# Graph attention in two layers: the stores of the exponentials on SP's queue instead of ACT's

## The diff under test

`keep`, which issues the store of a stored group, moves from ACT's program to SP's. On ACT it stood two groups behind the exponentials. On SP, step n of the loop first waits for the low part of group n and stores it, and then issues the transposing load of group n + 6; before, step n issued the load of group n. The waits of the load itself (`wait_slot`, the stores of its sources) are the same.

```diff
+EARLY = 6
@@ layer1, block.sync
+            def keep(n):
+
+                b, at, half = GROUPS[n]
+                sp.wait_ge(s_low, TURN[n] + 1)
+                rows = es_dram[pair_of(b, at)].rearrange("(t p) c -> p t c", p=P)
+                sp.dma_start(rows[:, half * GJ:(half + 1) * GJ, :],
+                             whole[:, n % ER, :].rearrange("p (t c) -> p t c", t=GJ)).then_inc(s_kept[n % ER], 16)
...
             for n in range(len(GROUPS)):
                 b, q = n // NG, n % NG
-                if not is_direct(n):
-                    load_mirrored(n)
+                if is_stored(n):
+                    keep(n)
+                if n + EARLY < len(GROUPS) and not is_direct(n + EARLY):
+                    load_mirrored(n + EARLY)
@@ layer1, block.scalar
-            def keep(n):
-
-                b, at, half = GROUPS[n]
-                act.wait_ge(s_low, TURN[n] + 1)
-                rows = es_dram[pair_of(b, at)].rearrange("(t p) c -> p t c", p=P)
-                act.dma_start(rows[:, half * GJ:(half + 1) * GJ, :],
-                              whole[:, n % ER, :].rearrange("p (t c) -> p t c", t=GJ)).then_inc(s_kept[n % ER], 16)
...
                 if is_direct(n):
                     make_exps(n)
-                if n >= 2 and is_stored(n - 2):
-                    keep(n - 2)
```

## The computation

```python
def _L1_gnn_ref(x, adj, beta):
    norm2 = jnp.linalg.norm(x, axis=1, keepdims=True)
    cos = beta[0] * (x @ x.T) / (norm2 @ norm2.T + 1e-07)
    masked = cos + (1.0 - adj) * -1000000000.0
    P = jax.nn.softmax(masked, axis=1)
    return P @ x

x = _layernorm(x + _L0_gnn_ref(x, ..., adj, ...), axis=-1)
x = _layernorm(x + _L1_gnn_ref(x, adj, beta), axis=-1)
```

## Where the time went without the edit

| what | value |
|---|---|
| time, median of 3 runs | 2486.04 us (2474.36 to 2497.02) |
| profiled execution, its own time | 2478.49 us |
| its span | 2476.7 us |
| busy share of PE, DVE, ACT | 88%, 87%, 58% |
| stores of the exponentials | 240, 512 KB each, 3.5 us from issue to landing (median) |
| 1500 to 1600 us: DVE busy, DMA share | 93.41 us, 0.63 |
| 2300 to 2400 us: DVE busy, DMA share | 80.61 us, 1.16 |

### One profiled run, no edit

The page is one execution under the profiler, slowest core; times in us unless marked ns, Lnnn a source line. Parts: engine busy times, 40 slices in busy tenths (PEclk is TensorE's granted clock), DMA queues, the critical chain, the costliest instruction groups (busy, mean ns, idle before and its releaser), DMA issues.

```text
span 2476.7 us, 38307 instructions
## 1 busy us (share of the span) xinstructions
PE 2167.8 (88%) x13502; PEld 1044.0 (42%) x13502; DVE 2166.3 (87%) x4385; ACT 1427.5 (58%) x1921; POOL 91.7 (4%) x69
## 2 busy tenths in 40 slices
PE   6699999999999999997898888888888788677776
PEld 6555555555555555543443333333333333233232
DVE  6988999989999999997899999999889897788786
ACT  2777777777777777766686775855554343232110
POOL 1000000000000000000000000000000000000000
PEclk9999999999999999999999999999999999999999
DMA  7588888888888888859646647477878999999999
GB/s 244 176 272 282 292 287 284 291 283 285 284 285 284 282 287 287 284 185 236 202 157 171 210 159 215 164 193 201 198 178 213 192 205 194 216 195 229 234 230 186
DMA packets 765246, 572.84 MB, mean 231 GB/s; under 512 B 526182, under 2 KB 567462, under 8 KB 765094
## 3 DMA queue, kind: packets, MB, share of 16 engines
q1 hardware_dynamic: 696486, 432.30, 65.9%
q10 hardware_dynamic: 65280, 125.84, 14.3%
q0 software_dynamic: 3328, 12.58, 1.5%
HBM read 298.00 MB, written 142.64 MB: 178 GB/s over the span
## 4 chain that ended last, share of the span: by engine, by line
issue 54%; POOL 0%; DVE 0%; ACT 0%; POOLq 0%; ACTq 0%
POOL rstd L1176 0%; ACT x_flat L1155 0%; POOLq L1174 0%; DVE y L579 0%; POOL rstd L647 0%; DVE stats L543 0%; ACTq L936 0%; DVE mv L551 0%; DVE inv L572 0%; DVE ve L556 0%; DVE shift L1251 0%; DVE y L577 0%; POOL rnorm L649 0%
## 5 line engine op out<-in xcount | busy, mean ns | idle before, releaser
L1087 PE MATMUL acc<-wts,mov 128*128 128x512 bf16 x3072 | 763.3, 392 | 236.5 <-DVE wts L1224 142.7
L789 ACT ACTIVATE upper<-f_row,f2big 128x512 bf16<-128x512 f32 x1024 | 655.1, 710 | 282.3 <-PE acc L751 278.5
L751 PE MATMUL acc<-upper,xw 128*128 128x512 bf16 x2048 | 610.0, 379 | 21.4 <-DVE lower L845 21.4
L751 PE MATMUL acc<-lower,xw 128*128 128x512 bf16 x2048 | 610.0, 379 | 0.0
L1125 ACT ACTIVATE exps<-scores,beta_shift,beta_scale 128x1024 f32<-128x1024 f32 x272 | 327.6, 1204 | 487.1 <-PE scores L1073 447.7
L1087 PEld LDWEIGHTS acc<-wts,mov 128*128 128x128 f16 x3072 | 292.8, 100 | 666.2 <-DVE wts L1224 198.6
L1073 PE MATMUL scores<-xnt 128*128 128x512 f16 x1632 | 405.2, 385 | 8.6 <-DMA xnt<-x_scratch 6.0
L1205 DVE TENSOR_TENSOR whole<-exps,whole 128x1024 bf16<-128x1024 f32 x272 | 330.5, 1222 | 75.7 <-ACT whole L1129 73.9
L1224 DVE TENSOR_TENSOR wts<-whole,mask 128x2048 bf16<-128x2048 bf16 x240 | 288.5, 1221 | 87.6 <-DMA whole<-exps_scratch 76.8
L838 DVE TENSOR_TENSOR upper<-upper,mask 128x2048 bf16<-128x2048 bf16 x256 | 307.7, 1222 | 48.1 <-ACT upper L789 40.9
L845 DVE TENSOR_TENSOR lower<-mask,upper 128x2048 bf16<-128x2048 bf16 x256 | 308.1, 1219 | 45.3 <-PE acc L751 45.3
(11 more groups left out here) (111 smaller groups left out, 661.6 us busy)
## 6 DMA issues: line engine op xcount, KB each, us to landing
stage<-in_adj SPq DMA_DIRECT2D x256, 1024.0 KB, 5.4
exps_scratch<-whole ACTq DMA_DIRECT2D x240, 512.0 KB, 3.5
x_scratch<-x_flat SPq DMA_DIRECT2D x16, 768.0 KB, 6.5
space<-in_L_gnn_inlayer POOLq DMA_DIRECT2D x8, 1024.0 KB, 11.0
f_row<-f_scratch SPq DMA_DIRECT2D x16, 256.0 KB, 5.3
x_blk<-in_x SPq DMA_DIRECT2D x16, 256.0 KB, 5.5
mov<-x_scratch SPq DMA_DIRECT2D x8, 512.0 KB, 5.3
x_blk<-x_scratch SPq DMA_DIRECT2D x16, 256.0 KB, 3.3
```

The source lines that it names most:

```text
L751: mm = nc.tensor.matmul(acc[:, par, w, :], xw[:, g * GJ0 + j, 2 * w + half, :], weights[:, j * BLK:(j + 1) * BLK], start=(first and half = ...
L789: ins = nc.scalar.activation(upper[:, g % UR, j * BLK:(j + 1) * BLK], f1_row[:, par, :], ACT.Relu, bias=f2big[:, jt:jt + 1], scale=BIG)
L1087: mm = nc.tensor.matmul(acc[:, b % 2, :], mov[:, jt, left, :], wts[:, n % WR, right, j * BLK:(j + 1) * BLK], start=(first and m == 0), sto ...
```

## On the chip

Run time went down by 0.59%.

The changed kernel takes 2469.45 us (median of 9 runs, 2462.69 to 2474.38), the kernel before 2481.29 us beside it (9 runs, 2463.75 to 2497.02): a ratio of 0.9941, 95% interval 0.9914 to 0.9969. It is faster by 0.6%, and its runs lie closer together. The profiled execution took 2462.69 us, with a span of 2460.9 us instead of 2476.7 us.

What follows compares the result with a forecast made beforehand. In layer 1 VectorE was taken as 93% busy while direct and mirrored groups mix, then waiting for transposing loads once nearly all are mirrored. 2486 - 8 + 7 = 2485 us, between 2455 and 2522.

Steps and rivals of the forecast that it cites:

- 8 us won on ACT: Layer 1, direct groups: 240 store issues cost ACT 24 us, of which VectorE would get back a third, 8 us.
- 7 us lost on SP's loads: Blocks 8 to 14 of layer 1: loads slip behind stores in SP's queue, about 1 us per block, +7 us.
- The reading under it: Direct stretch: exponential pairs follow in 2.42 us, the store's 0.38 us issue beside them; an issue costs ACT about 0.1 us.
- the loads' price: Blocks 8 to 14: loads were said to cost VectorE 87.6 us of idle time already.
- its strongest rival: Blocks 8 to 14: late-landing stores delay loads about 0.7 us on each of 56 stores, 2525 us; slower by over 1%: 0.22.
- That the early blocks hide all, thanks to a ring of eight slots: Early blocks: eight slots give each load some seven groups, about 17 us, hiding slips of a few microseconds.
- That a load waits, in the same queue, for a store to land: SP's queue: the load eight groups on waits for the store to land; loads slip a few microseconds where direct precede mirrored.

## Afterwards

### Why the time came out as predicted, and most of its reasons did not

The prediction was 2485 us, no difference, between 2455 and 2522 us. The measured 2469.45 us lies in the range and within 1%, but the gain is clear of noise, and the sum behind the forecast (8 us won on ACT, 7 us lost on SP's loads) was wrong in both of its terms. That the total still came out close was in part luck: a gain of some 28 us that was not foreseen met losses of 8.0 us in block 0 and 5.7 us in blocks 13 to 15.

**The main cause.** The kernel is faster because its stores no longer run on a second queue beside the transposing loads. The gain lies in blocks 8 to 12, which took 374.0 us instead of 401.7; VectorE's wait for the loads fell there from 38.7 to 18.5 us. Single transposing issues held SP for up to 10.9 us before and for at most 4.4 us after. Over these blocks an average 256-byte packet of a load took 23.1 ns before and 20.6 ns after, which over 208,900 packets on 16 engines is 32 us of transfer time less. In the worst stretch of block 12 it was far more: 42.9 ns and 2.67 MB in 14 us before, 23.7 ns and 3.69 MB after. With the stores put back on ACT and all else of the change kept, the kernel took 1.0082 times the time before; with the stores on GpSimd's queue 1.0059 times; with the stores on SP 0.9885 to 0.9941 times, in four kernels: the changed one, and those with small DMAs on ACT as well, with block 0's stores left on ACT, and with each store one group later. On one chip the kernel with the stores back on ACT took 2505.24 us and the one with each store one group later on SP 2464.19 us, so the queue was worth about 40 us there; by the ratios of the changed kernel and the one with the stores back on ACT, 0.9941 / 1.0082 = 0.986, it is some 35 us (two comparisons, on different chips). The net gain of 12 us is smaller because the new order and pace of SP's loads gain nothing by themselves: without the move of the queue they made the kernel 0.8% slower. That loss is not explained: it lies mostly in blocks 1 to 7, where single traces of unchanged code differ by 14 us.

**That ACT would give 8 us.** Without its issues of stores ACT was to give back 8 us of VectorE's waits. This step failed. VectorE's idle time behind ACT rose from 73.9 to 87.8 us; 8.0 us of the rise lie in block 0, where ACT itself once waited 8.8 us for a late store, and 8.0 us in blocks 1 to 7. With 240 small DMAs issued by ACT in place of the stores the kernel kept its gain, 0.9905 times before. The reading under it, two activations back to back in 2.42 us with the store's issue of 0.38 us beside them, was right, and should have led to a term of zero.

**That stores behind the transposes would hold the loads up in the late blocks, +7 us.** This step failed, with the wrong sign for blocks 8 to 12: they took 374.0 us instead of 401.7. It had also read the loads' price too high: of the 87.6 us of idle time before the mirrored weights 76.8 us were waits for loads, over the whole layer, and 38.7 us of them in blocks 8 to 12. The same holds for its strongest rival, a loss of 39 us from loads held up by late stores; that rival's 2525 us lay even outside the stated range. The fault was to take the duration of a transposing issue, 2.48 us in the median and 8.81 us at most, as given. The long ones were not a property of the loads but of what ran beside them: with the stores of blocks 8 to 14 left out of the kernel before, no issue there took over 3.50 us, while 11 in blocks 1 to 7 still took over 4.5 us, and the kernel took 0.9864 times before. The timeline offered a hint: 17.74 us for five loads, just where ACT was storing. The Trainium skill, "DMA: Bandwidth & Descriptors", section "Issuing engines are not separate DMA queues", says that DMAs from different engines run on the same 16 DMA engines and interleave, so that a second issuing engine saves only issue time. The runs agree that no bandwidth is gained by it, and go further: here the second queue cost more than 1% of the kernel. The same page, section "Queues, rings and completion order", says that a DMA engine switches between its queues packet by packet. Whether such switching is what lengthens the packets, no run here shows.

**That the early blocks hide all, thanks to a ring of eight slots.** Not contradicted for blocks 1 to 7 (616.3 and 614.2 us, within the scatter of single traces; VectorE's wait for loads fell by 10.0 us there and its wait behind ACT rose by 8.0), wrong for block 0, which the prediction did not look at. SP's queue was still busy with the layer's set-up; the first store left at 1167.2 us instead of 1145.6, and block 0 grew by 8.0 us. With only the stores of block 0 back on ACT it took 98.6 us instead of 105.2.

**That a load waits, in the same queue, for a store to land.** The prediction charged late loads with such waits. In the changed kernel the profile has no wait of SP for a landed store at all; where a late landing did cost was at the start of the layer, when ACT waited 8.8 us for a slot. Sending each store one group later from SP did not lose the gain (0.9900 times before). Left open: blocks 13 to 15, where only 6 stores are left, took 5.7 us more than before in the profiled run of the change. They took 1.8 to 6.3 us more in the other five kernels with the new order and pace of SP, also in the two with the stores on another queue, so the order and pace may be the cause; whether it is the shorter lead of the loads was not tried.

### What to carry to other kernels

When bulk stores and transposing loads overlap, look at the longest transposing issue and not only at the median, and check what the other queues do at that moment; if the long ones coincide with transfers of another queue, try both on one queue, taking turns. Before moving issues to a busy queue, look at what that queue has to do at the start of the stage: here the first stores left 22 us late. Leaving them where they were gave block 0 back 6.6 us, though whether the whole kernel kept it stayed unclear. A change with little net effect is worth cutting by stage: here -30 us and +14 us stood behind -16 us. But take the scatter of single traces first: identical code in blocks 1 to 7 took 616.3 and 630.4 us in two of them.

### What the runs showed of the hardware

- In a stretch of 14 us of block 12, DMA engines marked as busy to the same share (118% and 119%) moved 191 GB/s with the stores on a second queue and 264 GB/s with them on the queue of the transposing loads. Over blocks 8 to 12 it was 206 and 221 GB/s at shares of 0.99 and 0.96. The busy share doesn't show such a loss.
- The slowdown came with either of the two other queues: blocks 8 to 12 took 397.0 us with the stores on ACT's queue and 397.1 us with them on GpSimd's, and 374.0 us on SP's. With only 256 bytes per stored group on ACT's queue they took 375.3 us.
- A transposing issue of the same size took 1.98 us (median) and 3.50 us at most with no stores beside it, 2.49 us and 4.42 us over the whole changed kernel, with the stores on the same queue, and 2.24 us and up to 11.96 us with stores on another queue. So the traffic beside it shows in the longest issues; the median was lower with two queues than with one.
